# Value sums of two sequences in one head's 32 rows: a decoder layer on one Trainium2 core

## What was changed

The value sums of the two sequences of a tile now accumulate in the same 32 PSUM rows of a head: the weights of the second sequence are taken 16 columns earlier, so that its 8 sums and its softmax sum lie 16 rows below those of the first. Bank 6 then holds the value sums of all heads and both sequences of a tile, and one copy (128x512), four turns and one division per tile stand for two copies, eight turns and two divisions. The row of the maximum moves from row 3 to row 31 of each head's stack, the first scores use 31 rows, and no row of zeros is sent to the query stack before them. The order of the work on PE, ACT and DVE is adjusted; the rows of the output weights and of the value bias are reordered on the host.

```diff
-        zo = stk[1][0:GRP, 4 * HG * D:6 * HG * D].rearrange("p (a t) -> p a t", a=2)
+        zo = stk[1][0:GRP, 4 * HG * D:5 * HG * D].rearrange("p (a t) -> p a t", a=1)
...
-        rec = sb("rec", [P, 16])
+        rec = sb("rec", [P, 32])
...
-        oS = [cc[:, 0], cc[:, 1]]
+        oS = cc[:, 0]
...
-                sp.dma_start(qst[slot][3::32, b], zo[0:GRP, 0, :].rearrange("p (h t) -> p h t", h=HG)).then_inc(
-                    st_in[slot][b], 16)
...
-                sp.dma_start(qst[slot][3::32, b], mT[b].rearrange("p (h t) -> p h t", h=HG)).then_inc(
+                sp.dma_start(qst[slot][31::32, b], mT[b].rearrange("p (h t) -> p h t", h=HG)).then_inc(
...
-            def weighted(j, b):
-                act.wait_ge(pv_ok, 4 * j + 2 * b + 2)
+            def weighted(j):
+                act.wait_ge(pv_ok, 4 * j + 4)
                 if not (isinstance(j, int) and j < 1):
-                    act.wait_ge(nm_full, 2 * (j - 1) + b + 1)
-                act.activation(oS[b], ps[:, 6, :], ACT.Copy).then_inc(o_read, 1)
+                    act.wait_ge(nm_full, j)
+                act.activation(oS, ps[:, 6, :], ACT.Copy).then_inc(o_read, 1)
...
                 if not first:
-                    weighted(j - 1, 1)
+                    weighted(j - 1)
                 maxima(i, c, 1)
                 exps(j, 0, 0)
                 exps(j, 1, 1)
                 exps(j, 1, 0)
+                exps(j, 2, 1)
                 if not first:
                     back(j - 1)
-                exps(j, 2, 1)
+                exps(j, 2, 0)
                 if last > 1:
                     maxima(i, c + 1, 0)
-                exps(j, 2, 0)
-                weighted(j, 0)
                 exps(j, 3, 1)
...
-            def divide(j, b):
-                dve.wait_ge(nm_full, 2 * j + b + 1)
-                w = ps[:, 7, :].rearrange("p (n h r) -> p n h r", n=4, h=GRP)
-                dve.reciprocal(rec[:].rearrange("p (n h) -> p n h", n=4), w[:, :, :, HD]).then_inc(nm_rec, 1)
-                dve.wait_ge(nm_rec, 2 * j + b + 1)
-                if b == 0 and not (isinstance(j, int) and j < 1):
+            def divide(j):
+                dve.wait_ge(nm_full, j + 1)
+                w = ps[:, 7, :].rearrange("p (n r) -> p n r", r=16)
+                dve.reciprocal(rec[:], w[:, :, HD]).then_inc(nm_rec, 1)
+                dve.wait_ge(nm_rec, j + 1)
+                if not (isinstance(j, int) and j < 1):
                     dve.wait_ge(at_full, j)
-                dve.tensor_tensor(att.rearrange("p q (b c) -> p (q b) c", b=2)[:, :, 32 * b:32 * b + 32].rearrange(
-                    "p n (h d) -> p n h d", h=GRP), w[:, :, :, 0:HD],
-                                  rec[:].rearrange("p (n h a) -> p n h a", n=4, a=1).to_broadcast([P, 4, GRP, HD]),
+                dve.tensor_tensor(att.rearrange("p q (n d) -> p (q n) d", d=HD), w[:, :, 0:HD],
+                                  rec[:].rearrange("p (n a) -> p n a", a=1).to_broadcast([P, 32, HD]),
                                   ALU.mult).then_inc(nm_read, 1)
...
                 if not first:
-                    divide(j - 1, 1)
+                    divide(j - 1)
...
+                if last > 1:
+                    maxima(j + 1, 3, 1)
                 if not first:
                     residual(j - 1)
-                if last > 1:
-                    maxima(j + 1, 3, 1)
-                divide(j, 0)
...
-                head = slice(32 * g, 32 * g + 32)
+                head = slice(32 * g, 32 * g + 31)
...
-                    if hg == 0 and not (isinstance(j, int) and 2 * j + b == 0):
-                        pe.wait_ge(o_read, 2 * j + b)
+                    if u == 0 and not (isinstance(j, int) and j < 1):
+                        pe.wait_ge(o_read, j)
                     pe.wait_ge(e_ok, 8 * j + 2 * u + 2)
                 for g in range(GRP):
-                    last = pe.matmul(ps[32 * g:32 * g + 32, 6, hg * D:(hg + 1) * D],
-                                     vst[slot][:, k, hg, GRP * b + g, :],
+                    first = 32 * (HEADS * hg + GRP * b + g) - 16 * hg
+                    last = pe.matmul(ps[32 * g:32 * g + 32, 6, b * D:(b + 1) * D],
+                                     vst[slot][:, k].rearrange("p b h d -> p (b h d)")[:, first:first + 32],
                                      pt[2 * u + g // 2][:, g % 2, k * D:(k + 1) * D],
-                                     start=k == 0, stop=k == 1)
+                                     start=hg == 0 and k == 0, stop=hg == 1 and k == 1)
...
-            def divide(j, b):
-                take(nm_read, 2 * j + b + 1)
-                pe.wait_ge(o_read, 2 * j + b + 1)
+            def divide(j):
+                take(nm_read, j + 1)
+                pe.wait_ge(o_read, j + 1)
                 for q in range(2):
-                    for hg in range(HG):
-                        n = 2 * q + hg
-                        last = pe.transpose(ps[:, 7, n * P:(n + 1) * P], oS[b][:, hg * D + q * P:hg * D + (q + 1) * P],
+                    for b in range(2):
+                        n = 2 * q + b
+                        last = pe.transpose(ps[:, 7, n * P:(n + 1) * P], oS[:, b * D + q * P:b * D + (q + 1) * P],
                                             identf[:])
                 last.then_inc(nm_full, 1)
...
                 if not first:
-                    divide(j - 1, 1)
+                    divide(j - 1)
...
                 weigh(i, c, 0, 1)
+                turned(i, c, 2, 0, last > 1)
                 if last > 1:
                     maxima(i, c + 1, 0)
-                turned(i, c, 2, 0, last > 1)
                 weigh(i, c, 1, 0)
+                turned(i, c, 3, 1, last > 1)
                 weigh(i, c, 1, 1)
-                turned(i, c, 3, 1, last > 1)
                 if not first:
                     output(j - 1)
-                weigh(i, c, 2, 0)
                 turned(i, c, 3, 0, last > 1)
                 if last > 3:
                     project_qk(j + 3)
-                divide(j, 0)
+                weigh(i, c, 2, 0)
                 weigh(i, c, 2, 1)
...
-    att_w = np.stack([twice(a["xattn_Wv"]), twice(a["xattn_Wo"])], axis=1)
+    order = np.arange(P).reshape(2, 2, GRP, HD).transpose(1, 2, 0, 3).reshape(-1)
+    att_w = np.stack([twice(a["xattn_Wv"]), twice(a["xattn_Wo"])[order]], axis=1)
```

More of the change, by code:

```diff
@@ L323, in _ @@
             sp.dma_start(X[:], ctx_v).then_inc(ctx_in, 16)
-            sp.wait_ge(zo_ok, 6)
+            sp.wait_ge(zo_ok, 5)
             for stack in kst:
-                sp.dma_start(stack[3::32], zo[0:GRP, 1:2, :].to_broadcast([GRP, 2, 512]).rearrange(
+                sp.dma_start(stack[31::32], zo[0:GRP].to_broadcast([GRP, 2, 512]).rearrange(
                     "p b (h t) -> p b h t", h=HG)).then_inc(kone, 16)
@@ L447, in _ @@
                 if c == 0:
-                    pool.memset(zo[:, 0], 0.0).then_inc(zo_ok, 1)
-                    pool.memset(zo[:, 1], 1.0).then_inc(zo_ok, 1)
+                    pool.memset(zo, 1.0).then_inc(zo_ok, 1)
                 for stack in stacks:
@@ L466, in split @@
                     for b in range(2):
-                        pool.wait_ge(st_in[slot][b], 16 * 4 * (j // 2))
+                        pool.wait_ge(st_in[slot][b], 16 * 3 * (j // 2))
                         pool.wait_ge(k_in[slot][b], 16 * 3 * (j // 2))
@@ L791, in _ @@
             act.preload_act_table(ACT.Gelu_apprx_tanh)
-            weighted(NT - 1, 1)
+            weighted(NT - 1)
             def turn_x3(j, c):
@@ L1193, in step @@
                     maxima(j + 1, 0, 0)
-                if last == 1:
-                    variances(*FSPAN[0])
                 if last > 3:
@@ L1199, in step @@
                     maxima(j + 1, 0, 1)
+                if last == 1:
+                    variances(*FSPAN[0])
                 if last > 1:
@@ L1264, in _ @@
                 normalise3(j, j)
-            divide(NT - 1, 1)
+            divide(NT - 1)
             feed(0, 0)
@@ L1469, in score @@
                     pe.wait_ge(k_in[slot][b], 16 * 3 * (i + c // 2 + 1))
-                    pe.wait_ge(st_in[slot][b], 16 * 4 * (i + c // 2 + 1))
+                    pe.wait_ge(st_in[slot][b], 16 * 3 * (i + c // 2 + 1))
                 n = 16 * j + 4 * u + g
-                head = slice(32 * g, 32 * g + 32)
+                head = slice(32 * g, 32 * g + 31)
                 if not (isinstance(n, int) and n < 2):
@@ L1553, in back @@
                 take(at_read, j + 1)
-                pe.wait_ge(nm_read, 2 * j + 2)
+                pe.wait_ge(nm_read, j + 1)
                 for q in range(2):
@@ L1712, in _ @@
             for i in range(2):
-                bank7[0] = (nm_read, 4 * i + 1)
                 step(i, 1)
                 step(i, 2)
-            bank7[0] = (nm_read, 9)
             step(2, 1, 3)
@@ L1829 @@
                        for w in (a["xattn_Wq"], a["xattn_Wk"])], axis=1)
-    att_w = np.stack([twice(a["xattn_Wv"]), twice(a["xattn_Wo"])], axis=1)
```

(4 more changed lines are left out.)

## What the kernel has to compute

```python
    # _L0_xattn_ref(x, c, ...): x and c have the shape (b, 64 channels, 256)
    b, ch, t_t = x.shape
    h = N_HEADS                  # 8
    kc = ch // h                 # 8
    d_rope = int(kc * 0.5)
    q = _proj(Wq, bq, x)
    k = _proj(Wk, bk, c)
    v = _proj(Wv, bv, c)
    ...
    q = _rope(q, d_rope)
    k = _rope(k, d_rope)
    scores = jnp.einsum('bhqd,bhkd->bhqk', q, k) / jnp.sqrt(jnp.float32(kc))
    p_attn = jax.nn.softmax(scores, axis=-1)
    out = jnp.einsum('bhqk,bhkd->bhqd', p_attn, v)
    out = out.transpose(0, 1, 3, 2).reshape(b, ch, t_t)
    return _proj(Wo, bo, out)
    ...
    x = x + _L0_attn_ref(_layernorm(x, axis=-1), ...)
    x = x + _L0_xattn_ref(_layernorm(x, axis=-1), ctx_2048, ...)
    x = x + _L0_ffn_ref(_layernorm(x, axis=-1), ...)
```

## Baseline

| | us |
|---|---|
| median of 3 runs | 291.07 |
| lowest, highest | 291.06, 291.96 |
| the profiled execution's own time | 291.73 |
| span of the profile | 289.9 |
| busy PE, weight load of PE | 227.8, 125.7 |
| busy DVE, ACT, POOL | 234.0, 198.5, 106.6 |

### Its profile

How to read it: one execution, slowest core, us unless ns; L and a number is a source line. 1 busy time by engine, 2 the same in 40 slices (tenths; PEclk the granted TensorE clock), 3 DMA queues, 4 the chain that set the end, 5 groups by cost and what they waited for, 6 DMA issues and landing times. The chain is left out here.

```text
span 289.9 us, 5812 instructions
## 1 busy us (share of the span) xinstructions
PE 227.8 (79%) x2085; PEld 125.7 (43%) x2090; DVE 234.0 (81%) x470; ACT 198.5 (68%) x284; POOL 106.6 (37%) x150
## 2 busy tenths in 40 slices
PE   0097357897685775657989999999999999998994
PEld 0063134543444444423443344444444444347993
DVE  4949996988798998999787698989897888536663
ACT  2539135459888989671546697979797978884562
POOL 6981993000041051473344081726354910100000
PEclk9999959999797996795555899999999999999998
DMA  6960000019004000010100101010111110000111
GB/s 205 393 226 1 0 0 2 0 33 381 20 3 147 1 2 0 22 33 0 30 23 25 30 14 45 20 44 17 42 26 42 29 36 3 3 0 2 36 57 54
DMA packets 12594, 14.87 MB, mean 51 GB/s; under 512 B 2312, under 2 KB 10648, under 8 KB 12568
## 3 DMA queue, kind: packets, MB, share of 16 engines
q1 hardware_dynamic: 12568, 14.52, 15.6%
HBM read 10.17 MB, written 1.05 MB: 39 GB/s over the span
## 5 line engine op out<-in xcount | busy, mean ns | idle before, releaser
L1052 DVE TENSOR_REDUCE mx<-ps 128x2 f16<-128x512 f32 x128 | 81.9, 687 | 12.9 <-PE ps L1476 12.2
L1476 PE MATMUL ps<-xpp 32*128 32x256 f16 x256 | 44.5, 300 | 4.4 <-DVE mx L1052 4.1
L456 POOL TENSOR_TENSOR taps<-taps,ropet 128x512 f32<-128x512 f32 x16 | 21.0, 1310 | 50.5 <-ACT taps L632 50.5
L745 ACT ACTIVATE xc<-ps 128x1024 f32<-128x1024 f32 x32 | 30.6, 1003 | 7.3 <-PE ps L1507 7.3
L1507 PE MATMUL ps<-xpp 32*128 32x256 f16 x256 | 27.5, 287 | 0.4 <-ACT xc L745 0.4
L1324 PE MATMUL ps<-W,xq 128*128 128x512 bf16 x91 | 23.1, 396 | 5.6 <-ACT xq L556 1.9
L1476 PEld LDWEIGHTS ps<-xpp 32*128 32x128 f16 x256 | 13.2, 95 | 19.9 <-DVE mx L1052 18.1
L1524 PE MATMUL ps<-xc,dtt 128*32 128x256 f32 x256 | 20.5, 419 | 0.0
L745 ACT ACTIVATE al<-ps 128x1024 f32<-128x1024 f32 x16 | 16.3, 1020 | 3.0 <-PE ps L1507 2.9
L1256 DVE TENSOR_TENSOR uu<-ps,uu 128x1024 fp8e4<-128x1024 f32 x8 | 9.8, 1225 | 9.0 <-ACT uu L810 6.6
L745 ACT ACTIVATE pp<-ps 128x1024 f32<-128x1024 f32 x16 | 16.1, 1010 | 1.1 <-PE ps L1507 1.1
(11 more groups left out here) (174 smaller groups left out, 587.9 us busy)
## 6 DMA issues: line engine op xcount, KB each, us to landing
xpp<-xpp SPq DMA_DIRECT2D x96, 32.0 KB, 1.9
W<-w_x SPq DMA_DIRECT2D x1, 2048.0 KB, 13.0
W<-w_gate SPq DMA_DIRECT2D x1, 2048.0 KB, 7.6
X<-x_in SPq DMA_DIRECT2D x2, 512.0 KB, 4.9
W<-w_dt SPq DMA_DIRECT2D x1, 1024.0 KB, 8.4
W<-w_lin SPq DMA_DIRECT2D x1, 1024.0 KB, 10.3
X<-ctx_in SPq DMA_DIRECT2D x1, 1024.0 KB, 5.4
out<-R SPq DMA_DIRECT2D x8, 128.0 KB, 1.7
```

What stands on the lines that cost most here:

```text
L456: pool.tensor_tensor(tqk[:, n], tqk[:, n], ropet[:], ALU.mult).then_inc(qk_add[n], 1)
L745: act.activation(pt[2 * u + q], ps[:, p:p + 2, :], ACT.Exp).then_inc(e_ok, 1)
L1052: dve.tensor_reduce(mx[b][:, hg, :, 2 * pair + e], ps[:, e, :].rearrange("p (q k) -> p q k", q=2), AX, ALU.max, negate=True).then_inc(s_re ...
L1476: yield pe.matmul(ps[:, g % 2, q * D:(q + 1) * D], qst[slot][head, b, hg, q * P:(q + 1) * P], kst[slot][head, b, hg, :], start=True, stop= ...
```

## A guess before measuring

PE and DVE together were taken to set the pace, ACT close behind. Some 0.58 us a tile over seven to eight overlapped tiles made 4.2 us: 291.1 - 4.2 = 286.9 us, range 283.6 to 290.2.

## Measured

Change in run time: -0.47%.

| | before | after |
|---|---|---|
| median of 5 runs, us | 291.08 | 290.01 |
| lowest to highest, us | 291.06 to 291.96 | 289.6 to 290.79 |
| the profiled execution's own time, us | 291.73 | 289.81 |
| span of the profile, us | 289.9 | 287.9 |

The ratio of after to before is 0.9953, with a 95% interval of 0.9930 to 0.9976: faster, by 0.7 to 2.0 us, where 4.2 us were forecast. The means differ by 1.4 us, the medians by 1.1 us.

A forecast was written before the change was run, and what follows sets the result against it.

The forecast's parts named there:

- one saving of 0.58 us a tile: Attention tiles: a saving between 0.4 us (DVE's bound) and 0.85 us (PE's), put at some 0.58 us a tile.
- seven to eight tiles: Attention stage: the number of overlapped tiles over which the saving per tile was counted, 4.2 us in all.
- PE's four turns: Value sums on PE: four of eight 128x128 turns per tile go away, estimated at about 0.65 us.
- the wait for the copy: Value sums on PE waiting for ACT's copy: 0.4 us a tile, to halve at best.
- DVE's 0.4 us: Division on DVE: two pairs costing 1.09 us a tile become one wider pair of 0.7 us, 0.4 us saved.
- 0.18 us of idle time: DVE ahead of a reciprocal: idle time counted as saved on top of the division's 0.4 us.
- The wider multiply and reciprocal that stay: Remaining division on DVE, with twice the elements: estimated at 0.7 us, the multiply near 474 ns.
- ACT gives back 0.6 us: Value-sum copies on ACT: one of two 597 ns copies per tile goes away, 0.6 us given back.
- The strongest way to a slower time: PE: regrouped value sums delay next scores some 0.3 us a tile more than saved, giving 293.3 us; slower had chance 0.07.
- 31 rows cost what 32 did: Score matmuls on PE: 31 rows expected to cost the same as 32, their number unchanged.
- The transfers of the row of zeros: DMA queue: the zero rows' transfers were said to leave it; no size was given.

## Review

### Why the forecast of 4.2 us met 1.1 us

The direction was right, the size three to four times too large. The main cause: the forecast made one saving of 0.58 us a tile out of what each engine would be spared, and counted it for seven to eight tiles. In the traces a steady tile gained 0.28 us (13.80 to 13.52 us). PE's four turns gave 0.39 us of it where 0.65 us were forecast (put back, they cost that much), and the new order of the work, which the sum put at nothing, took about 0.2 us back: with the old order three steady tiles gained 0.48 us. If the turns are worth as much in the old order, which no run tried, about 0.1 us a tile is left for all that DVE and ACT were spared and for the wait for the copy. And only four tiles are of this kind: from the second tile to the end the traces differ by 2.0 us, before it by nothing. The medians moved by 1.1 us, the means by 1.4 us, with an interval of 0.7 to 2.0.

- **The step that failed: the savings of the engines averaged into 0.58 us a tile, with DVE's 0.4 us and its 0.18 us of idle time as the least of it.** DVE's busy time did fall by 0.31 us (1,088 to 773 ns of division a tile), and the idle time ahead of the reciprocal vanished. But the division that went away lay at the end of a tile's work, where DVE next waits for scores anyway. With that division cut to a remnant in the kernel before, 0.15 us of DVE's work a tile less, each of four steady tiles took 13.79 us, as before, and the waits for scores grew instead. There DVE's load bounded nothing. In the two tiles without a query and key projection it isn't so: they fell by 0.25 and 0.09 us in the same run.
- **The wider multiply and reciprocal that stay were put too low, and stand on the path.** They are among DVE's score maxima, on the chain of waits, and grew from 252 + 292 to 348 + 425 ns, where 0.7 us were forecast. Of these 0.7 us the 474 ns set down for the multiply leave 226 ns for the reciprocal, less than the 252 ns of one half as wide. With half of the merged division taken away (0.24 us), the two last tiles fell by 0.24 us, but the four steady ones by 0.05 us on average: the longer operation cost little there. The Trainium skill, "VectorE: DVE Perf Modes", section "The TRN2 errata — SBUF-src ops pay a fixed extra latency per instruction", says that an operation costs a fixed part and a part per element, and that small tiles pay the fixed part each time; the trace agrees for the multiply (292 ns for 128 elements, 425 ns for 256, hence an estimate of some 160 ns fixed), and this is what DVE's busy time won by merging.
- **That PE is spared four turns had the mechanism right and the term, 0.65 us, too large.** Put back ahead of the output projection, four turns showed 0.59 us on the chain, but the projection behind them fell from 0.63 to 0.43 us, and a tile grew by 0.39 us only. This is a price in that place alone; elsewhere in a tile it wasn't tried.
- **That the waits for the copy halve at best was too low.** They went from 0.33 us a tile to none. In the changed kernel PE's waits for maxima rose by 0.33 us and those for exponentials by 0.43 us a tile; with the old order and the new arithmetic neither rise is there (maxima 1.55 us a tile, 1.5 us before the change). So the new order brought these waits.
- **That ACT gives back 0.6 us was so.** No piece of ACT stands in the chain of the steady tiles of the changed kernel, so it was probably worth nothing by itself; no run tried it alone.
- **The strongest way to a slower time, that the regrouped value sums hold back scores, came true in part.** With the old order of the work and the new arithmetic, three steady tiles took about 13.3 us: the new order costs 0.2 us in each. It gives 0.2 us in each of the last two tiles and 0.4 us at the end, and the time was the same (0.9941 against 0.9953, each to the kernel before). In that run one steady tile took 14.50 us, with 1.03 us on PE that the profile doesn't explain.
- **Seven to eight tiles were too many.** The 0.28 us are gained in the four steady tiles; the next two gained 0.27 and 0.13 us, the rest up to the end 0.5 us, and the first tile nothing that shows.
- **That 31 rows cost what 32 did held:** the score matmul took 298 ns after and 300 ns before. The transfers of the row of zeros gave nothing that shows: in three steady tiles PE waited 0.4 us for a transfer in either kernel.

That DVE's saving might come back as a wait was to be seen in the timeline of before: DVE waits for scores behind the second division (0.57 us) and not behind the first.

```profile
208.20 1.29 DVE L1052 TENSOR_REDUCE mx<-ps 128x2 f16<-128x512 f32 x2 [0.57 <-PE ps L1476]
```

After the change a steady tile has 5.9 us that DVE paces and 7.5 us that PE paces, by its chain of waits. The Trainium skill, "Perfetto Trace Analysis", section "Optimization Strategy", says that the most contended engine can change between regimes of a kernel, and that gaps are to be sought within a regime. This trace agrees, with two regimes within 13.5 us.

The traces differ by more than the medians, as the profiled execution of before took 291.73 us, 0.65 us above its median, and that of after 289.81 us, 0.20 us below. What the first tile contributes stays open: in six traces its end (the second tile's value copy) lies anywhere from 165.96 to 168.18 us, and two kernels that are alike up to the last division of that tile differ by 1.6 us (the kernel before and the one with the small second division).

### What to carry to other kernels

Find out for each operation that a change removes which engine paces just that stretch, by what the neighbours wait for right behind it; a sum over the engine's whole busy time counts savings that come back as waits. Where a change also reorders the work, measure the order by itself: here it cost 0.2 us in a steady tile, two fifths of what the rest gained there, and gave it back elsewhere. And price a removal by putting it back at its place: a piece on the chain of waits may be worth less than its length, the turns two thirds of it, the added half of the division a fifth of it in the steady tiles.

### What the runs showed that was not expected

In the first tile PE's granted clock is at half (0.50, the lower of its two levels, 1.2 of 2.4 GHz) for a time that differs from trace to trace. It came back to full between 161 and 162 us in the trace of before and between 163 and 164 us in that of after (a stretch and its length; busy time and count of PE, PEld, DVE, ACT and POOL; PE's granted clock; the DMA's share and GB/s):

```profile
161.00:162.00 1.00, 0.89 (x14) 0.15 (x8) 0.18 (x2) 0.49 (x1) 0.00 (x0) 0.68 0.12 33
```

```profile
163.00:164.00 1.00, 1.00 (x12) 0.32 (x10) 0.72 (x2) 0.48 (x1) 0.00 (x0) 0.65 0.00 0
```

In either trace PE was busy for the whole of the microsecond before this one. In the kernel with the small second division, the same program up to there as before, the clock was back before 160 us (1.00 from 160 to 161 us), and its second tile began 1.6 us earlier. A shift of that size can hide a gain of 0.28 us a tile in single runs; the period of the four steady tiles doesn't move with it (13.80 and 13.79 us).
